# One layout for the nine steps of a batch, with needs written per piece and a bonus for short pieces

**Profiler page.** How to read it: one execution, slowest core, us unless ns; L and a number is a source line. 1 busy time by engine, 2 the same in 40 slices (tenths; PEclk the granted TensorE clock), 3 DMA queues, 4 the chain that set the end, 5 groups by cost and what they waited for, 6 DMA issues and landing times. The chain is left out here.

```text
span 5431.1 us, 103637 instructions
## 1 busy us (share of the span) xinstructions
PE 4288.0 (79%) x31740; PEld 3609.1 (66%) x31740; DVE 3330.4 (61%) x13439; ACT 2413.8 (44%) x6341; POOL 3012.6 (55%) x2902
## 2 busy tenths in 40 slices
PE   3447788888887778888988678888888788888986
PEld 2446666777776666767777566677777666777774
DVE  3666666666666666666565666666666666666331
ACT  1224444554444444455444444445444444444541
POOL 1655655566555555566646665656655466666700
PEclk9667787887897788788777778788778777788875
DMA  1223322333322332233333232233332233333410
GB/s 25 76 62 84 85 83 77 85 87 82 85 83 80 84 83 83 78 88 83 84 77 83 79 84 80 79 84 91 81 80 79 79 88 86 88 88 91 104 41 1
DMA packets 262032, 426.45 MB, mean 79 GB/s; under 512 B 103904, under 2 KB 104480, under 8 KB 261472
## 3 DMA queue, kind: packets, MB, share of 16 engines
q1 hardware_dynamic: 164000, 229.42, 14.6%
q0 software_dynamic: 92288, 189.06, 14.4%
q10 hardware_dynamic: 5184, 1.18, 0.1%
HBM read 418.23 MB, written 1.18 MB: 77 GB/s over the span
## 5 line engine op out<-in xcount | busy, mean ns | idle before, releaser
L623 POOL DMA_INDIRECT rows<-kv_table,row_i x2880 | 2993.5, 1039 | 2152.9 <-POOLq L621 1309.1
L1035 ACT ACTIVATE weight<-lifted_ps 128x512 f32<-128x512 f32 x864 | 514.7, 596 | 1464.4 <-ACTq L1034 1455.9
L784 PE MATMUL lifted_ps<-part,spread 128*128 128x128 bf16 x10368 | 1017.7, 240 | 164.5 <-PEq L779 130.1
L761 PE MATMUL found_ps<-table,weight 128*128 128x128 f32 x6912 | 1104.2, 310 | 11.9 <-PEq L756 11.5
L784 PEld LDWEIGHTS lifted_ps<-part,spread 128*128 128x128 bf16 x10368 | 851.7, 110 | 225.4 <-issue 200.5
L761 PEld LDWEIGHTS found_ps<-table,weight 128*128 128x128 f32 x6912 | 982.7, 219 | 26.5 <-issue 18.9
L1014 ACT ACTIVATE rows<-rows,row_w 128x128 f32<-128x128 f32 x2880 | 874.3, 391 | 138.1 <-ACTq L1011 134.6
L786 PE MATMUL lifted_ps<-barred,closed 128*128 128x128 bf16 x3456 | 827.5, 239 | 0.0
L1366 DVE TENSOR_TENSOR rows<-rows 128x1024 f32<-128x1024 f32 x540 | 421.0, 780 | 262.8 <-DVEq L1362 209.2
L651 PE MATMUL heads_ps<-kT,qmT 64*128 64x512 f32 (+3 forms) x960 | 495.1, 632 | 71.3 <-PEq L670 49.2
L675 PE MATMUL heads_ps<-vm,heads_probsT 128*128 128x64 f32 x2880 | 454.7, 316 | 54.6 <-PEq L824 46.2
(11 more groups left out here) (207 smaller groups left out, 5615.7 us busy)
## 6 DMA issues: line engine op xcount, KB each, us to landing
table<-slots SPq DMA_DIRECT2D x864, 256.0 KB
rows<-kv_table,row_i POOLq DMA_INDIRECT x2880
out<-outt ACTq DMA_DIRECT2D x36, 32.0 KB
patch<-x_in SPq DMA_DIRECT2D x64, 16.0 KB
w_s<-w SPq DMA_DIRECT2D x2, 256.0 KB, 4.3
posb<-pos SPq DMA_DIRECT2D x1, 256.0 KB, 2.9
b_s<-b SPq DMA_DIRECT2D x1, 256.0 KB, 5.0
keys_bd<-keysT SPq DMA_DIRECT2D x16, 8.0 KB, 1.7
```

The source lines that it names most:

```text
L623: pool.indirect_dma_start(out=rows[:, q % RING, r, :], out_offset=None, in_=kv_table, in_offset=bass.IndirectOffsetOnAxis(ap=row_i[:, i % ...
L761: last = mm(found[:, g * P:(g + 1) * P], weight[:, n % 2, m * P:(m + 1) * P], table[:, n % STREAM, m * P:(m + 1) * P], start=(c + m == 0), ...
L784: mm(o, s, part[:, w, g * P:(g + 1) * P], start=(w == 0), stop=False)
L1035: nc.scalar.activation(weight[:, n % 2, :], lifted[:], ACT.Exp).then_inc(weight_ready, 1)
```

**Timings so far.**

| what | before |
|---|---|
| median of three runs | 5447.2 us |
| profiled execution, its span | 5433.11 us, 5431.1 us |
| TensorE busy | 4288.0 us (79%) |
| VectorE busy | 3330.4 us (61%) |
| ScalarE busy | 2413.8 us (44%) |
| GpSimd busy (issues of the gather) | 3012.6 us (55%) |
| granted TensorE clock, mean | 0.784 |
| share of 16 DMA engines: table stream, gather | 14.6%, 14.4% |

**Computes.**

```python
h = concat(patches @ W.T + b + pos_embed, text_table[x_txt])          # (4, 1152, 64)
n = layernorm(h); h = h + softmax(q(n) @ k(n).T) * 64**-0.5 @ v(n)    # one head, no mask
n = layernorm(h)
s0, s1 = scores of 64 half keys each, for 8 heads                     # n @ Wq_pk @ keys
best 16 of each half -> 16x16 sums -> best 16 pairs, softmax weights  # (token, head, 16)
k = sum_j w_j * keys_table[pair_j]; v = sum_j w_j * values_table[pair_j]
h = h + causal_attention(n @ Wq, k, v, 8 heads) @ Wo
n = layernorm(h); h = h + causal_attention(n @ W_qkv + b, 1 head) @ W_proj + b_proj
n = layernorm(h)
p = softmax(n @ gate_w + gate_b); two best experts weighted by p
h = h + sum_e p_e * (gelu(n @ W1[e] + b1[e]) @ W2[e] + b2[e])
```

**Modification.**

`plan` is now given all chains of a batch's nine steps at once (the loop body, and the last batch, each as one plan; the steps before the loop as another), so that pieces of neighbouring steps can be mixed on an engine. What a chain needs is written per piece: `heads` of a tile needs `gather` and `lookup` of that tile, `select` of a tile needs `select` of the one before, and so on. The fetch of GpSimd stands in the plan as a chain of 20 us pieces. The choice among pieces that could begin within 0.1 us is now by the rest of the chain less 100 times the piece's own duration (`BRIEF`), and the estimated durations are new. The instructions are the same; their order on TensorE, ScalarE and VectorE is not. The new durations of `heads_stages` and `tail_stages` are left out below.

```diff
@@ -61,58 +61,64 @@
 LEAD = 3
 HANDOVER = 0.2
 SLACK = 0.1
-ENGINES = ('pe', 'act', 'dve')
+BRIEF = 100
 TOPS = 4
 TOP_STAGES = 2 * HEADS // TOPS
 
-def ops(at=0, **us):
-
-    return at, tuple(us.items())
-
-
-LANDING = 22
-TOP16 = ops(dve=5.0)
-SELECT = [ops(pe=2, dve=1.5), ops(act=1.5), ops(pe=2, act=1.7), ops(pe=2, dve=4.8), ops(pe=0.3, act=0.4),
-          ops(pe=0.9, act=0.7), ops(pe=1.8, act=1.1)] + [ops(dve=0.1, pe=0.05)] + TOP_STAGES * [TOP16] \
-    + [ops(dve=4.2), ops(dve=4.8), ops(dve=6), ops(dve=6), ops(dve=5)] \
-    + [ops(dve=2.8), ops(dve=2.4), ops(dve=4.5)] + [ops(dve=0.7, act=0.5), ops(dve=0.8)]
+def ops(**us):
+
+    return tuple(us.items())
+
+
+TOP16 = ops(dve=4.1)
+SELECT = [ops(pe=2, dve=1.45), ops(act=1.5), ops(pe=1.2, act=1.7), ops(pe=2.1, dve=3.5), ops(pe=0.2, act=0.35),
+          ops(pe=0.9, act=0.65), ops(pe=1.8, act=1.05), ops(dve=0.1, pe=0.05)] + TOP_STAGES * [TOP16] \
+    + [ops(dve=3.1), ops(dve=4.7), ops(dve=4.6), ops(dve=4.4), ops(dve=4), ops(dve=2.7), ops(dve=2.4), ops(dve=3.9)] \
+    + [ops(dve=0.7, act=0.4), ops(dve=0.8)]
 SELECT_PSUM = 7
-
+MARKED = 8 + TOP_STAGES
 
 
 def select_stages(i):
 
-    return [ops(act=2.4, pe=2, dve=1.5)] + SELECT[1:] if i == 0 else SELECT
-
-
-GATHER = [stage for g in range(SPARSE) for stage in (ops(LANDING * g, act=2.6), ops(act=2.6), ops(dve_=3))]
-LOOKUP = [ops(pe=0.9, act=0.8), ops(dve=0.8, act=0.7), ops(dve=2)] + [
+    return [ops(act=2.4, pe=2, dve=1.45)] + SELECT[1:] if i == 0 else SELECT
+
+
+FETCH = SPARSE * [ops(pool=20)]
+GATHER = SPARSE * [ops(act=2.5), ops(act=2.5), ops(dve_=2.95)]
+LOOKUP = [ops(pe=0.5, act=0.6), ops(dve=0.7, act=0.6), ops(dve=1.4)] + [
     stage for n in range(DENSE * CHUNKS) for stage in (
-        ops(pe=0.95, act_=0.75), ops(pe=0.95) if n % (CHUNKS // HALVES) else ops(pe=0.95, dve_=0.8))] \
-    + [ops(pe=0.95), ops(act=1.6)]
-FRONT = [ops(pe=0.3, act=0.4), ops(pe=0.3, dve=4.4), ops(pe=0.3, act=0.4), ops(pe=0.8, act=0.8), ops(pe=0.1)]
+        ops(pe=0.95, act_=0.65), ops(pe=0.95) if n % (CHUNKS // HALVES) else ops(pe=0.95, dve_=0.75))] \
+    + [ops(pe=0.95), ops(act=1.3)]
+FRONT = [ops(pe=0.2, act=0.3), ops(pe=0.3, dve=3.1), ops(pe=0.2, act=0.3), ops(pe=0.7, act=0.7), ops(pe=0.05)]
+
+
+def lengths(n):
+
+    return 0.16 * -(-n // 4) + 0.107 * n, 0.5 + 0.106 * n, 0.25 + 0.125 * n
 
 
...
@@ -147,57 +153,55 @@
     nodes, ends = [], [{} for _ in chains]
     for n, (_, after, times) in enumerate(chains):
         before, beside, own = None, {}, {}
-        for k, (first, stage) in enumerate(times):
+        for k, stage in enumerate(times):
             needs = [x for x in (before, beside.pop(k - 2, None)) if x is not None]
-            if k in after:
-                needs.append(after[k])
+            needs += [y for y in after if y[0] == k]
             for e, us in stage:
                 side, e = e.endswith('_'), e.rstrip('_')
                 x = len(nodes)
-                nodes.append((n, k, e, us, first, needs + [y for y in [own.get(e)] if y is not None]))
+                nodes.append((n, k, e, us, needs + [y for y in [own.get(e)] if y is not None]))
                 own[e] = x
                 if side:
                     beside[k] = x
                 else:
                     before, needs = x, [x]
-            ends[n][k] = before
-    nodes = [(n, k, e, us, first, [ends[y[0]][y[1]] if isinstance(y, tuple) else y for y in needs])
-             for n, k, e, us, first, needs in nodes]
+            ends[n][k] = [x]
+        ends[n][None] = list(own.values())
+    nodes = [(n, k, e, us, [x for y in needs for x in (ends[y[1]][y[2]] if isinstance(y, tuple) else [y])])
+             for n, k, e, us, needs in nodes]
     follow = collections.defaultdict(list)
     for x, node in enumerate(nodes):
-        for y in node[5]:
+        for y in node[4]:
             follow[y].append(x)
-
-    def length(x):
-        if x not in known:
-            known[x] = nodes[x][3] + HANDOVER + max((length(y) for y in follow[x]), default=0)
-        return known[x]
-
-    known = {}
-    for x in reversed(range(len(nodes))):
-        length(x)
+    waits = [len(node[4]) for node in nodes]
+    line = [x for x in range(len(nodes)) if waits[x] == 0]
+    for x in line:
+        for y in follow[x]:
+            waits[y] -= 1
+            if waits[y] == 0:
+                line.append(y)
+    assert len(line) == len(nodes)
+    rest = {}
+    for x in reversed(line):
+        rest[x] = nodes[x][3] + HANDOVER + max((rest[y] for y in follow[x]), default=0)
     free, done, made = collections.Counter(), {}, collections.defaultdict(list)
-    todo = set(range(len(nodes)))
-    heads = {(n, e): [x for x in range(len(nodes)) if nodes[x][0] == n and nodes[x][2] == e]
-             for n in range(len(chains)) for e in ENGINES}
-    while todo:
-        ahead = []
-        for line in heads.values():
-            if line and all(y in done for y in nodes[line[0]][5]):
-                n, k, e, us, first, needs = nodes[line[0]]
-                ahead.append((max([first, free[e]] + [done[y] for y in needs]), line[0]))
-        soon = min(ahead)[0]
-        begin, x = max((c for c in ahead if c[0] <= soon + SLACK), key=lambda c: known[c[1]])
-        n, k, e, us, _, _ = nodes[x]
-        heads[n, e].pop(0)
+    waits = [len(node[4]) for node in nodes]
+    ready = {x: 0.0 for x in range(len(nodes)) if waits[x] == 0}
+    while ready:
+        soon = min(max(t, free[nodes[x][2]]) for x, t in ready.items())
+        x = max((x for x, t in ready.items() if max(t, free[nodes[x][2]]) <= soon + SLACK), key=lambda x: rest[x] - BRIEF * nodes[x][3])
+        n, k, e, us, _ = nodes[x]
         made[e].append((n, k))
-        free[e] = begin + us
-        done[x] = begin + us + HANDOVER
-        todo.remove(x)
+        free[e] = max(ready.pop(x), free[e]) + us
+        done[x] = free[e] + HANDOVER
+        for y in follow[x]:
+            waits[y] -= 1
+            if waits[y] == 0:
+                ready[y] = max(done[z] for z in nodes[y][4])
     return made, max(free.values())
 
 
-def run(name, *chains):
+def run(name, chains):
 
 
     done = [0] * len(chains)
@@ -219,32 +223,47 @@
 def all_steps(name, engine, loaded, front, select, gather, lookup, heads, tail):
 
 
-    def step(b, s, last=False):
-
-        def at(chain, k):
-            return chain(b + 1, k - NT) if k >= NT else chain(b, k)
-
-        def there(k):
-            return not last or k < NT
-
-        chains = []
-        if there(s):
-            chains.append((at(heads, s), {}, heads_stages(s % NT + 1)))
-        if there(s + 1):
-            chains.append((at(gather, s + 1), {2: (0, 0)} if there(s) else {}, GATHER))
-            chains.append((at(lookup, s + 1), {len(LOOKUP) - 1: (0, 0)} if there(s) else {}, LOOKUP))
-        if there(s + LEAD):
-            chains.append((at(select, s + LEAD), {}, select_stages((s + LEAD) % NT)))
-        late, times = [], []
-        if not last and s in FRONT_TILES:
-            late += [front(b + 1, i) for i in FRONT_TILES[s]]
-            times += FRONT * len(late)
-        if s > 0:
-            late.append(tail(b, s - 1))
-            times += tail_stages(s)
-        if late:
-            chains.append((chain_of(*late), {0: (len(chains) - 1, SELECT_PSUM)} if there(s + LEAD) else {}, times))
-        run(name, *chains)
+    def steps(b, which, last=False):
+
+        made = {}
+
+        def add(kind, t, chain, times, *after):
+            made[kind, t] = chain, after, times
+
+        def at(chain, t):
+            return chain(b + 1, t - NT) if t >= NT else chain(b, t)
+
+        for s in which:
+            t = s + LEAD
+            if not last or t < NT:
+                add('select', t, at(select, t), select_stages(t % NT), (0, ('select', t - 1), None),
+                    (0, ('late', s - 1), None), (MARKED, ('gather', t - KEPT), None),
+                    (MARKED, ('lookup', t - KEPT), None))
+            t = s + 1
+            if t >= 0 and (not last or t < NT):
+                add('fetch', t, iter(FETCH), FETCH, (0, ('fetch', t - 1), None), (0, ('select', t), None),
+                    *((g, ('gather', t - (g < RING)), 3 * ((g - RING) % SPARSE) + 2) for g in range(SPARSE)))
+                add('gather', t, at(gather, t), GATHER, (0, ('gather', t - 1), None), (2, ('heads', t - 1), 0),
+                    *((3 * g, ('fetch', t), g) for g in range(SPARSE)))
+                add('lookup', t, at(lookup, t), LOOKUP, (0, ('lookup', t - 1), None), (0, ('select', t), None),
+                    (len(LOOKUP) - 1, ('heads', t - 1), 0))
+            t = s
+            if t >= 0 and (not last or t < NT):
+                add('heads', t, at(heads, t), heads_stages(t % NT + 1), (0, ('heads', t - 1), None),
+                    (0, ('gather', t), None), (0, ('lookup', t), None))
+            late, times = [], []
+            if not last and s in FRONT_TILES:
+                late += [front(b + 1, i) for i in FRONT_TILES[s]]
```

(44 more changed lines are left out.)

**Outcome.** Run time went down by 4.2%.

The changed kernel takes 5213.67 us (median of four runs, 5209.07 to 5249.23) against 5452.17 us of the kernel before beside it: a ratio of 0.9582, 95% interval 0.9546 to 0.9618, or 238 us less. The profiled execution of the changed kernel is the slowest of its four, 5249.23 us, so the two traces differ by 184 us, not by 238. It is also the one with the lowest granted clock of the four, 0.805; the others had 0.809 to 0.819.

The account below looks back on a forecast made before the run. TensorE was taken to bound the loop, with 18% idle; 97 and 47 us saved make 144, 96 net of 3600 after new waits, 133 over the steady work: 5447 - 133 = 5314, say 5310 us, range 5160 to 5440.

Parts of the forecast that it names:

- The prediction's term: TensorE's idle time at four waits: 144 us less, 96 net of 3600 after new waits, 133 over the steady part.
- four waits: TensorE at L663, L784, L637 and L909: 382 of 639 us idle; 97 of 195 and 47 of 187 us to go.
- the granted clock: TensorE's clock, 0.79 to 0.82, should stay or rise slightly with a denser TensorE; nothing counted for it.
- waits for an exponential and for the lookup's weights: TensorE at L663 (106 us) and L784 (89 us): bonus and mixing help most; half, 97 of 195 us, goes.
- layer-norm waits: TensorE at L637, 133 us: waits for serial chains no order shortens; only other work in the gap helps, a quarter goes.
- the experts' wait: TensorE at L909, 54 us: waits for serial chains no order shortens; a quarter goes by other work in the gap.
- The other side: VectorE's selection put last delays GpSimd's gather and `heads`, some 2 us in each of 36 steps: 5520 us; slower 0.21.
- the forecast of faster: Whole kernel: chance 0.72 of being faster by over 0.2%, 0.07 of staying within 0.2%.

**Why the forecast of the time held and its mechanism did not.**

**The main cause.** The kernel became faster, from 5452.2 to 5213.7 us (ratio 0.9582, 0.9546 to 0.9618), because the nine steps of a batch are mixed in one order *and* short pieces are preferred in it. Three orders of this design, told apart only by the plan's estimate of a hand-over between engines (0.15, 0.2 as in the change, 0.25 us), took 5279, 5214 and 5300 us; the same three with each step planned by itself took 5498, 5348 and 5360. Mixing gave 219, 134 and 60 us, on average 138, and every mixed order beat every unmixed one. Without the preference for short pieces the mixed layout took 5503.7 us, slower than the kernel before by 1.1%. In its trace VectorE and ScalarE ran long pieces while TensorE waited for short ones: 55 instead of 6 us of selection pieces in its waits for a layer norm's output, 59 instead of 2 us of row weighting in those for an exponential, over 3600 us. So mixing pays together with the preference. The preference alone shows no gain: unmixed, the orders took 5402 us on average with it, and the one order without it took 5371.0. The two figures without the preference, and the one of the durations below, come from one order each.

**What is luck.** The mean of the three mixed orders, 5264 us, is 185 us below the kernel before (about 5449); the other 50 us of the measured gain belong to the one order that came out, as an estimate from three. The remainder between the kernel before and the unmixed orders (their mean is 47 us below it) can't be told from the scatter of such orders, which lie up to 150 us apart. The old estimates of durations put back into the mixed layout cost 187 us (5401.1), more than the 87 that the mixed orders lie apart, so good estimates probably count there; only one such order was run.

**The prediction's term was on the wrong side of the account.** It took 144 us off TensorE's idle time at four waits (for a layer norm's output, an exponential, the lookup's weights and the experts), 133 after new waits and over the steady part, and of the granted clock, which it expected to stay or rise slightly, it wrote "I count nothing for it". In the traces idle time rose by 11 us, from 1143 to 1154, and the four waits hold 401 us of 3600 instead of 382. What fell is TensorE's busy time for the same instructions, by 195 us (4288.0 to 4093.3), with the granted clock up from 0.784 to 0.805. Cutting each trace's busy time by its clock records (the first 108 us, with some 43 us of busy time, have none and are left out) gives:

```
TensorE busy, us        at 1.2 GHz   at 2.4 GHz   as work at full speed
before                       1858         2387                    3316
after                        1481         2570                    3310
steps planned alone          1496         2565                    3313
```

The last column is the high part plus half of the low: the work is the same within 0.2%, and 377 us less of the busy time was spent at the low level; half of that, 188 us, is the missing busy time. So two steps of the prediction failed: the idle time that it took off at the four waits, 144 us, was not saved, and the clock, put at nothing, gave 188 us. Why the clock rose is open. TensorE did not become denser (79% busy before, 78% after), so the total of its idle time doesn't decide it; what does was not tested.

That the clock is a lever, and not only follows a tighter order, shows in the old order: with ten useless products ahead of each of 108 waits for a layer norm it took 5347.3 us instead of 5449.3 (ratio 0.9807, 0.9782 to 0.9832) and the clock rose to 0.820. The kernel's own products were busy 4099 us there instead of 4288, 1434 us of them at 1.2 GHz instead of 1858. The Trainium skill says in "TensorE: Matmul & The Clock Gate", section "What's actually happening", that "the default state is throttled, and activity releases the throttle"; this run agrees, 0.784 to 0.820 with products added and the order left as it was.

Two comparisons are to be kept apart. Against the unmixed layout with the same preference, mixing took idle time away in all three pairs of profiled executions (hand-over 0.15, 0.2, 0.25), 117, 87 and 79 us, while busy time changed by -97, -12 and +17 us; at 0.2 the changed kernel's profiled execution is its slowest, with the lowest clock, so busy time may have fallen more there. Against the kernel before, the three unmixed orders are busy 108 to 183 us less, with a clock of 0.791 to 0.803 instead of 0.784, but idle 96 to 170 us more. The idle time that mixing saved cancels against this, and what is left shows as faster products. Which of the other parts (durations, fetch chain, preference, start) brought the clock up was not separated.

The busy time of TensorE is itself partly a model. The Trainium skill says so in "Perfetto Trace Analysis", section "Tensor Engine Instruction (MATMUL, LD_WEIGHTS)": its profile time is "a model, not a measurement". No run here shows the true ends; the account above rests on the same model on both sides.

**Which waits yield.** The prediction said that half of the waits for an exponential and for the lookup's weights would go. Per 3600 us, in which 4.3% more products pass, the first fell from 106 to 92 us and the second rose from 89 to 117. It said that the layer-norm waits would shrink by a quarter; they rose from 133 to 164. Of these two only the experts' wait fell, from 54 to 28. Nor is the layer norm's wait independent of the order, as the prediction had it: in the mixed layout without the preference for short pieces it held 264 us. The gain doesn't sit at single waits: in the changed kernel it sits in the four steps with the shortest attention, which end 64 us sooner per turn of the loop (552 to 488), while the five long ones take 540 more products for 24 us more. With the steps planned alone each keeps its products, and the two parts take 535 and 742 us. The other mixed orders move some 330 and 300 products (528 and 739 us at a hand-over of 0.15, 535 and 731 at 0.25), so all three mixed orders do this, but the size is that of the lucky one.

**The other side** was that VectorE's long selection pieces, put last by the bonus, would delay the gather. GpSimd's wait for rows and slots fell from 899 to 749 us over the same stretch, though its longest rose from 43.6 to 61.7 us. The loss feared from the bonus came from its absence.

**Why the number came near.** 5310 with 5160 to 5440 holds 5214, and the forecast of faster was right. But that is luck in good part. The forecast 137 us of gain came from a term that measured nothing; in the traces, which lie 184 us apart, the whole difference came from one counted as nothing. Another hand-over estimate would have made the time 5279 or 5300 us.

**What to carry to other kernels.**

A static order over a longer horizon gained 2.5% here, on the average of three orders (138 of 5402 us), but it needed a rule that keeps the short pieces of the feeding engines ahead of the long ones; without it this layout lost. Run several orders of one design before a part of it is given credit: here a change of 0.05 us in one estimate moved the time by 12 to 150 us. And when an engine is busy less with the same instructions, look at its clock before its waits.

**What was not expected of the hardware.**

Useless work made the kernel before faster: 1080 bf16 products of 384 columns, put ahead of 108 waits, added 191 us of busy time counted at full speed (3507 less 3316 us, cut by the clock records as above), and the kernel took 102 us less, since its own products were busy 189 us less at a higher clock and the useless ones fell in part into idle time (1143 to 1045 us). The clock also differs between executions of one program: the changed kernel's six recorded executions had clocks of 0.805, 0.807, 0.809, 0.810, 0.818 and 0.819 and took 5249, 5237, 5217, 5222, 5210 and 5209 us, in the main the lower clock with the longer time.
